# Attention layer on eight cores: three score slots, one bank for the sums, one for auxiliary steps, and the values of two units in one piece

## The chip, the cores and the metric

The kernel runs on all 8 cores of one Trainium2 chip, the same program on each core, with no traffic between them. The time is the device time of the slowest core, in microseconds (us). TensorE, VectorE, ScalarE, GpSimd and the DMA queues of a core work side by side and wait for each other by semaphores.

## What is computed

The input x has 2 sequences of 2048 tokens with 256 channels. Cut to what matters:

```python
def attention(x):                      # 16 heads of 16 channels
    q, k = split(x @ W_attn); v = heads(x)
    y  = softmax(causal(q @ k.T / 4)) @ v
    e  = v[1:] - y[:-1]
    ka = sigmoid(0.02 * (x[:-1] @ W_k2) / 4)
    qa = -leaky_relu(-q[1:] / 4, 0.02)
    y2 = tril(qa @ ka.T) @ e           # shifted by one token
    return (y + y2) @ W_proj
x = x + layernorm(attention(layernorm(x)))
h = silu(xn @ wg.T) * (xn @ wu.T)      # xn = layernorm(x), 768 hidden channels
x = x + layernorm(h @ wd.T)
```

## The kernel before

**Who does what.** Each core owns 512 queries of one sequence. It works through a window of 2048 tokens, in four blocks of 512, so that its own tokens are the last block. For the three earlier blocks it also computes the attention output, since the second, linear attention needs e of every earlier token; of them it keeps a running state. The own block is cut into two stretches of 256 queries. The attention output of each own stretch goes through projection, two layer norms and the feed-forward network.

**Units.** A stretch has four groups of four heads, 20 groups in all. A group is worked through in units, 156 in all: 4, 8 and 12 per group in the first three stretches, 7 and 8 in the own ones. A unit is 128 keys by 512 queries (or twice 128 keys by 256 queries) for four heads. It consists of

- two score halves of two heads each (line 966), written to two banks of PSUM each,
- an exponential per half on ScalarE (line 555), from PSUM to the ring `probs` of three units in SBUF,
- on the diagonal a mask on VectorE (line 754),
- the values (line 983): four heads side by side in column tiles, accumulated in a bank of `o_ps` over the units of the group. VectorE copies it out (line 745) at the end of the group.

**Order on TensorE.** It is written out: for each unit the first score half, the values of two units back (`LAG = 2`), the second score half, and then the auxiliary steps that `schedule()` puts behind this unit. A score half waits until the exponential of two halves before has read its slot. `values` waits for the exponentials, for masks, and for the sums of two groups before to be copied out.

**Auxiliary steps.** `schedule()` lists them by unit; each engine walks through the same list. Those that use a bank: X (transposes of the tokens), S (query and key features), F (the features of W_k2), B (a bound on the scores), T (transposes of the group's output), G (adds to the state), K (transposes), A and Y (the linear attention of an own group), M (its states), P (projection), N, U0 to U5 and D (the feed-forward network). A number behind the letter is the group or the part. ScalarE or VectorE or both read the bank and add to `read[b]`; the next step on the same bank waits for that. Before, the steps take the two banks of `aux_ps` in turn. P and D stay in their bank while VectorE computes moments, an inverse root and the result from it, in several steps (`attended`, `fed`). Steps with a unit below 0 are the opening; those behind unit 155 are the tail, where the last stretch goes through T19, M19, Y19, the projection and the feed-forward network with nothing beside it.

Where the change falls in the schedule, by unit: S steps of three blocks at units 2 to 5, 32 to 35, 60, 61, 64 and 65; Y and A of the same unit at 108, 115, 122, 138, 146 and 154; N behind A at 139; U0 to U5 of the first own stretch at 140, 141, 142, 144, 145 and 146, with T17 at 143, M17 at 145 and Y17 and A at 146; D at 148.

**PSUM before:** `s_ps` 4 banks (two slots), `o_ps` 2, `aux_ps` 2.

## Time and profile before

| | us |
|---|---|
| median of 3 runs | 447.49 |
| lowest and highest | 447.17, 448.74 |
| the profiled execution's own time | 449.08 |
| its span (slowest core, core 1) | 447.3 |
| spans of the eight cores | 441.8 to 447.3 |
| mean granted TensorE clock, core 1 | 0.943 |

The span is the time from the first to the last instruction on the slowest core; the own time of the execution is 1.8 us longer. TensorE's busy time is made of modelled ends, so distances between starts say more than lengths. Opening, attention and tail take about 34, 376 and 37 us of the span.

### The profile page before, as it was taken

To read this page: it belongs to the slowest core of one execution; us is meant where nothing else is said; L and a number is where in the kernel's file an instruction comes from. 1 tells how busy PE (TensorE), PEld (TensorE's weight loads), DVE (VectorE), ACT (ScalarE), POOL (GpSimd) and SP (SyncE) were. 2 spreads that over 40 slices of the span, in tenths; PEclk is the share of its full clock that TensorE was granted. 3 is DMA by queue.
4 is the path that set the end of the run, shared out by engine and by line. 5 is a ranking of instruction groups with operands and counts; after the bars stand their busy time and mean duration, and the time that the engine had idled before them with its cause. 6 is when DMAs were issued, how large, how long until landed. Compare 5 with 4: busy or idle time off the path is not lost.

```text
span 447.3 us, 8976 instructions; the slowest of 8 cores (441.8 to 447.3 us)
## 1 busy us (share of the span) xinstructions
PE 392.5 (88%) x3490; PEld 170.0 (38%) x3490; DVE 224.2 (50%) x594; ACT 304.2 (68%) x372; POOL 60.6 (14%) x74
## 2 busy tenths in 40 slices
PE   7859995999989799899989679999999997998882
PEld 2343342323334223234322124544545453545452
DVE  4682764665452655543643303133324778664545
ACT  1236673688868589778999658898895985583041
POOL 6021040301003111001400001110000003100010
PEclk9986998599999889999999959999999999999998
DMA  6767553002280102304103252311010000000000
GB/s 149 150 186 177 146 156 97 2 1 70 91 182 2 39 1 71 107 1 119 49 21 127 60 121 78 120 31 18 12 40 1 7 3 6 2 25 1 1 1 24
DMA packets 35561, 27.92 MB, mean 62 GB/s; under 512 B 10913, under 2 KB 34722, under 8 KB 35490
## 3 DMA queue, kind: packets, MB, share of 16 engines
q1 hardware_dynamic: 35506, 27.19, 23.1%
q8 instruction: 34, 0.56, 0.5%
q14 instruction: 21, 0.17, 0.1%
HBM read 16.69 MB, written 10.49 MB: 61 GB/s over the span
## 4 chain that ended last, share of the span: by engine, by line
PE 64%; ACT 11%; issue 10%; DVE 10%; DMA 4%; SPq 0%; ACTq 0%; DVEq 0%
PE o_ps L983 23%; PE s_ps L966 15%; ACT probs L555 8%; PE aux_ps L1038 6%; PE aux_ps L1065 4%; PE aux_ps L1046 3%; PE s_ps L1173 2%; PE aux_ps L1056 2%; PE aux_ps L1111 2%; DMA x_block<-in_x 1%; PE aux_ps L1120 1%; DMA q_stack<-parts_dram 1%; DVE e_padded L862 1%; PE aux_ps L1088 1%; DMA parts_dram<-parts_sb 1%
## 5 line engine op out<-in xcount | busy, mean ns | idle before, releaser
L555 ACT ACTIVATE probs<-s_ps 128x1024 f32<-128x1024 f32 (+3 forms) x312 | 273.1, 930 | 64.2 <-PE s_ps L966 62.2
L983 PE MATMUL o_ps<-probs,v_and_one 128*32 128x256 f32 (+3 forms) x1728 | 157.1, 462 | 3.5 <-DVE probs L754 2.6
L966 PE MATMUL s_ps<-q_stack,k_stack 52*128 52x256 f16 (+3 forms) x864 | 116.6, 321 | 26.9 <-issue 15.9
L966 PEld LDWEIGHTS s_ps<-q_stack,k_stack 52*128 52x128 f16 x864 | 33.8, 95 | 154.1 <-ACT probs L555 97.0
L754 DVE TENSOR_TENSOR probs<-probs,causal 128x256 f32<-128x256 f32 x128 | 52.3, 443 | 28.2 <-ACT probs L555 27.7
L983 PEld LDWEIGHTS o_ps<-probs,v_and_one 128*32 128x32 f32 x1728 | 41.8, 111 | 49.6 <-issue 35.7
L502 POOL TENSOR_TENSOR e_padded<-v_next,y_padded 128x256 f32<-128x256 f32 (+1 forms) x20 | 12.8, 642 | 214.2 <-DVE y_padded L769 197.0
L1038 PE MATMUL aux_ps<-xn_t,w_all 128*128 128x512 f32 x64 | 31.5, 618 | 0.2 <-ACT xn_t L573 0.2
L663 DVE SCALAR_TENSOR_TENSOR parts_sb<-aux_ps,part_scale,parts_sb 128x512 f16<-128x512 f32 x16 | 12.0, 750 | 22.7 <-ACT parts_sb L580 22.4
L899 DVE RECIPROCAL ka_exp<-ka_exp 128x256 f32<-128x256 f32 x12 | 20.3, 1724 | 4.8 <-issue 4.8
L580 ACT ACTIVATE parts_sb<-aux_ps,part_scale 128x512 f16<-128x512 f32 x16 | 11.0, 690 | 16.2 <-PE aux_ps L1038 16.2
L745 DVE COPY o_t<-o_ps 128x512 f32<-128x512 f32 (+1 forms) x20 | 11.6, 582 | 20.3 <-PE o_ps L983 20.1
L493 POOL TENSOR_SCALAR ka_tokens<-ka_exp,valid 128x256 f32<-128x256 f32 x16 | 14.7, 924 | 48.7 <-DVE ka_exp L899 32.6
L761 DVE TENSOR_SCALAR inv_sum<-aux_ps 128x16 f32<-128x16 f32 (+1 forms) x20 | 3.4, 171 | 31.7 <-PE aux_ps L1056 31.4
L1065 PE MATMUL aux_ps<-e_padded,ka_tokens 128*128 128x64 f32 x128 | 19.3, 291 | 0.0
L1065 PEld LDWEIGHTS aux_ps<-e_padded,ka_tokens 128*128 128x128 f32 x128 | 16.7, 199 | 3.8 <-issue 3.4
L1046 PE MATMUL aux_ps<-w_all,xn_t 128*128 128x256 f32 x64 | 17.4, 422 | 0.0
L912 DVE SCALAR_TENSOR_TENSOR local_products<-aux_ps,qa_unscale,before 128x512 f32<-128x512 f32 x16 | 12.0, 748 | 10.3 <-PE aux_ps L1079 9.6
L481 POOL TENSOR_SCALAR ka_exp<-ka_exp 128x512 f32<-128x512 f32 x6 | 9.2, 1530 | 53.1 <-ACT ka_exp L593 53.1
L1038 PEld LDWEIGHTS aux_ps<-xn_t,w_all 128*128 128x128 f32 x64 | 10.9, 191 | 11.9 <-issue 10.5
L597 ACT CAST x1n_t_hi<-aux_ps 128x512 f16<-128x512 f32 x2 | 1.2, 586 | 20.6 <-PE aux_ps L1103 20.6
L1046 PEld LDWEIGHTS aux_ps<-w_all,xn_t 128*128 128x128 f32 x64 | 12.8, 208 | 3.1 <-issue 1.1
(128 smaller groups left out, 334.7 us busy)
## 6 DMA issues: line engine op xcount, KB each, us to landing
parts_dram<-parts_sb SPq DMA_DIRECT2D x20, 256.0 KB, 2.9
k_stack<-parts_dram SPq DMA_DIRECT2D x16, 192.0 KB, 3.4
q_stack<-parts_dram SPq DMA_DIRECT2D x16, 192.0 KB, 3.9
parts_dram<-parts_sb SPq DMA_DIRECT2D x20, 128.0 KB, 3.1
x_block<-in_x SPq DMA_DIRECT2D x4, 512.0 KB, 6.3
xn_dram<-xn_block SPq DMA_DIRECT2D x4, 512.0 KB, 4.7
v_next<-xn_dram SPq DMA_DIRECT2D x12, 128.0 KB, 2.5
ka_stack<-parts_dram SPq DMA_DIRECT2D x4, 192.0 KB, 3.4
```

Of the source, the lines that this page charges most:

```text
L493: nc.gpsimd.tensor_scalar(kan[:, n % 2, i], kex[:, i], valid[:, tile:tile + 1], None, ALU.mult).then_inc(kan_ready, 1)
L502: nc.gpsimd.tensor_tensor(e[:, 0:k, :, 0:D], vnext[:, q % 2, 0:k].rearrange("p i (j d) -> p i j d", d=D), y[:, 0:k, :, 0:D], ALU.subtract) ...
L555: nc.scalar.activation(pr[:, unit % PRING, half, :, t0:t1], s_ps[:, 2 * half:2 * half + 2, t0:t1], ACT.Exp, scale=exp_scale).then_inc(prob ...
L663: last = nc.vector.scalar_tensor_tensor(hi_lo[:, s, 1], src, scale, hi_lo[:, s, 0], ALU.mult, ALU.subtract).then_inc(lo_ready, 1)
L754: nc.vector.tensor_tensor(tile, tile, causal[:].unsqueeze(1).to_broadcast([P, 2, P]), ALU.min).then_inc(masked, 1)
L899: nc.vector.reciprocal(kex[:, i], kex[:, i]).then_inc(inverse_ready, 1)
L912: nc.vector.scalar_tensor_tensor(am[:, c], bank.rearrange("p (j t) -> p j t", j=HG), usc[:], before[:].unsqueeze(1).to_broadcast([P, HG, P ...
L966: last = nc.tensor.matmul(s_ps[:, 2 * half + odd, at + t0:at + LEN[q]], ks[of, pair, chunk * P:(chunk + 1) * P], qs[of, pair, OFF[q] + t0: ...
L983: last = nc.tensor.matmul(o_ps[PAD * j:PAD * (j + 1), q % 2, t0:LEN[q]], va[:, chunk, v0:v0 + PAD], pr[:, unit % PRING, j // 2, j % 2, at ...
L1038: last = nc.tensor.matmul(bank, w[:, k, c0:c0 + P], xt[:, k], start=(k == 0), stop=(k == KT - 1))
L1046: last = nc.tensor.matmul(bank[:, i * C:(i + 1) * C], xt[:, k, tok], w[:, k, 0:C], start=(k == 0), stop=(k == KT - 1))
L1065: last = nc.tensor.matmul(bank[:, r * CG:(r + 1) * CG], kan[:, n % 2, c0 + c, m * P:(m + 1) * P], e[:, c, :, 0:D], start=(c == 0), stop=(c ...
```

## The change

- `s_ps` gets six banks: three slots. Score half number k (counted over all units) takes slot k mod 3 and waits for the exponential three halves before.
- `o_ps` and `aux_ps` become one bank each. The values of a group's first unit wait for the copy of the group just before.
- The values are issued in odd units only, those of three and of two units back one behind the other, between the unit's two score halves.
- Auxiliary steps behind units 0 to 155 all use one bank. In the opening and the tail, where the upper score banks are not in use, steps take three banks in turn. The projection of the tail is summed up in a bank of `s_ps`.
- P and D of the first own stretch are copied to SBUF by VectorE, and the moments and the results come from there.

```diff
@@ -64,7 +64,7 @@
 TINY = 1e-30
 
 PRING = 3
-LAG = 2
+SLOTS = 3
 HALF = BLK // 2
 CPH = HALF // P
 
@@ -145,16 +145,31 @@
 BANKLESS = ("L", "R", "V", "E", "Z")
 STEPS = schedule()
 
-USES = [(name, args) for _, name, args in STEPS if name not in BANKLESS]
+
+
+def place_steps():
+    banks, uses, turn = {}, [0] * 3, 0
+    for at, name, args in STEPS:
+        if name in BANKLESS:
+            continue
+        b = 0 if 0 <= at < ALL else turn % 3
+        turn += 1
+        uses[b] += 1
+        banks[name, args] = b, uses[b]
+    return banks
+
+
+PLACES = place_steps()
+OPENING_USES = [max([0] + [use for (at, name, args) in STEPS if at < 0 and name not in BANKLESS for (bank, use) in [PLACES[name, args]] if bank == b]) for b in range(3)]
 
 
 def bank_of(name, *args):
-    return USES.index((name, args)) % 2
+    return PLACES[name, args][0]
 
 
 def use_of(name, *args):
 
-    return USES.index((name, args)) // 2 + 1
+    return PLACES[name, args][1]
 
 
 def steps_after(unit):
@@ -269,11 +284,11 @@
         va = sb("v_and_one", [P, T // P, VROW], F32)
         pr = sb("probs", [P, PRING, 2, 2, BLK], F32)
 
-        s_ps = ps("s_ps", [P, 4, BLK])
-        o_ps = ps("o_ps", [P, 2, BLK])
-        aux = ps("aux_ps", [P, 2, BLK])
-
-        tail_ps = o_ps[:, GROUPS % 2]
+        s_ps = ps("s_ps", [P, 2 * SLOTS, BLK])
+        o_ps = ps("o_ps", [P, BLK])
+        aux_ps = ps("aux_ps", [P, BLK])
+        aux = [aux_ps[:], s_ps[:, 5], s_ps[:, 4]]
+        tail_ps = s_ps[:, 3]
 
 
         x_in = [sem(f"x_in{i}") for i in range(2)]
@@ -291,7 +306,7 @@
         qa_chain, qa_ready = sem("qa_chain"), sem("qa_ready")
         peaks, bound_chain, flag_ready = sem("peaks"), sem("bound_chain"), sem("flag_ready")
 
-        up, read = [sem(f"up{b}") for b in range(2)], [sem(f"read{b}") for b in range(2)]
+        up, read = [sem(f"up{b}") for b in range(3)], [sem(f"read{b}") for b in range(3)]
         scores_up, probs_ready, masked, pv_done, o_read = sem("scores_up"), sem("probs_ready"), sem("masked"), sem("pv_done"), sem("o_read")
         inv_chain, v_in, e_ready = sem("inv_chain"), [sem("v_in0"), sem("v_in1")], sem("e_ready")
         gm_sums, gm_chain, gm_ready, as_in = sem("gm_sums"), sem("gm_chain"), sem("gm_ready"), [sem("as_in0"), sem("as_in1")]
@@ -550,9 +565,10 @@
                     unit = FIRST[q] + u
                     t0, t1 = first_query(q, u) if PACK[q] == 1 else 0, PACK[q] * LEN[q]
                     for half in range(2):
+                        slot = 2 * ((2 * unit + half) % SLOTS)
                         act.wait_ge(scores_up, 2 * unit + half + 1)
                         at_least(act, pv_done, unit - PRING + 1)
-                        nc.scalar.activation(pr[:, unit % PRING, half, :, t0:t1], s_ps[:, 2 * half:2 * half + 2, t0:t1], ACT.Exp, scale=exp_scale).then_inc(probs_ready, 1)
+                        nc.scalar.activation(pr[:, unit % PRING, half, :, t0:t1], s_ps[:, slot:slot + 2, t0:t1], ACT.Exp, scale=exp_scale).then_inc(probs_ready, 1)
 
                 def hidden_high(n, m):
                     act.wait_ge(h_ready, NH * (n - OWN) + m + 1)
...
@@ -742,7 +758,7 @@
                     if q:
 
                         step_up(dve, "T", q - 1)
-                    nc.vector.tensor_copy(ot[:, 0:LEN[q]], o_ps[:, q % 2, 0:LEN[q]]).then_inc(o_read, 1)
+                    nc.vector.tensor_copy(ot[:, 0:LEN[q]], o_ps[:, 0:LEN[q]]).then_inc(o_read, 1)
 
                 def mask(q, u):
                     unit = FIRST[q] + u
@@ -814,20 +830,21 @@
 
                     z = n - OWN
                     tail = n == NS - 1
-                    sums = tail_ps if tail else aux[:, bank_of("P", n)]
+
+                    sums = token_rows(tail_ps) if tail else [x1[:, i, :] for i in range(CPH)]
                     if part == 0:
                         if tail:
                             dve.wait_ge(a_up, 1)
                         else:
-                            step_up(dve, "P", n)
+                            bank, done, use = taken("P", n)
+                            nc.vector.tensor_copy(x1[:].rearrange("p i c -> p (i c)"), bank).then_inc(done, 1)
+                            dve.wait_ge(done, use)
                         dve.wait_ge(own_in, 16)
-                        moments(token_rows(sums), 0, z)
+                        moments(sums, 0, z)
                     elif part == 1:
                         rsqrt(0, z)
                     elif part == 2:
-                        normed(a, token_rows(sums), 0, z, a_normed)
-                        if not tail:
-                            dve.sem_inc(read[bank_of("P", n)], 1)
+                        normed(a, sums, 0, z, a_normed)
                         nc.vector.tensor_tensor(x1[:], x_own[:, z * CPH:(z + 1) * CPH], a[:], ALU.add).then_inc(x1_ready, 1)
                     elif part == 3:
                         dve.wait_ge(x1_ready, z + 1)
@@ -873,15 +890,18 @@
                 def fed(n, part):
 
                     z = n - OWN
-                    bank = aux[:, bank_of("D", n)]
+                    tail = n == NS - 1
+                    src = token_rows(aux[bank_of("D", n)]) if tail else [a[:, i, :] for i in range(CPH)]
                     if part == 0:
-                        step_up(dve, "D", n)
-                        moments(token_rows(bank), 2, z)
+                        bank, done, use = taken("D", n)
+                        if not tail:
+                            nc.vector.tensor_copy(a[:].rearrange("p i c -> p (i c)"), bank).then_inc(done, 1)
+                            dve.wait_ge(done, use)
+                        moments(src, 2, z)
                     elif part == 1:
                         rsqrt(2, z, EPS / (2 * WSCALE) ** 2)
                     else:
-                        normed(a, token_rows(bank), 2, z, f_normed)
-                        dve.sem_inc(read[bank_of("D", n)], 1)
+                        normed(a, src, 2, z, f_normed)
                         nc.vector.tensor_tensor(x1n[:], a[:], x1[:], ALU.add).then_inc(out_ready, 1)
 
                 def step(name, args):
@@ -942,7 +962,7 @@
                         with dve.If(slow > 0):
                             maxima(n)
                     for u in range(UNITS[q]):
-                        if u == LAG and q:
+                        if u == 2 and q:
                             o_evac(q - 1)
                         for name, args in steps_after(FIRST[q] + u):
                             step(name, args)
@@ -956,31 +976,36 @@
             def _(pe):
                 def scores(q, u, half):
                     unit = FIRST[q] + u
-
-                    at_least(pe, probs_ready, 2 * unit + half - 1)
+                    slot = 2 * ((2 * unit + half) % SLOTS)
+
+                    at_least(pe, probs_ready, 2 * unit + half - SLOTS + 1)
+                    if unit == 1 and half == 0:
+                        for b in (1, 2):
+                            pe.wait_ge(read[b], OPENING_USES[b])
                     pair = q % NG * 2 + half
                     for at, chunk in chunks_of(q, u):
                         t0 = first_query(q, chunk) if PACK[q] == 1 else 0
                         for odd in range(2):
                             of = slice(odd * ROW_HALF, odd * ROW_HALF + KROWS)
-                            last = nc.tensor.matmul(s_ps[:, 2 * half + odd, at + t0:at + LEN[q]], ks[of, pair, chunk * P:(chunk + 1) * P], qs[of, pair, OFF[q] + t0:OFF[q] + LEN[q]],
+                            last = nc.tensor.matmul(s_ps[:, slot + odd, at + t0:at + LEN[q]], ks[of, pair, chunk * P:(chunk + 1) * P], qs[of, pair, OFF[q] + t0:OFF[q] + LEN[q]],
                                                     start=True, stop=True)
                     last.then_inc(scores_up, 1)
 
-                def values(q, u):
-                    unit = FIRST[q] + u
+                def values(unit):
+                    q = max(p for p in range(GROUPS) if FIRST[p] <= unit)
+                    u = unit - FIRST[q]
                     pe.wait_ge(probs_ready, 2 * unit + 2)
                     if PACK[q] * u >= DIAG[q]:
                         pe.wait_ge(masked, MASKS[q] + 2 * (PACK[q] * (u + 1) - DIAG[q]))
                     if u == 0:
                         pe.wait_ge(va_ready, min(q // NG, OWN) + 1)
 
-                        at_least(pe, o_read, q - 1)
+                        at_least(pe, o_read, q)
                     for at, chunk in chunks_of(q, u):
                         t0 = first_query(q, chunk)
                         for j in range(HG):
                             v0 = (q % NG * HG + j) * VW
-                            last = nc.tensor.matmul(o_ps[PAD * j:PAD * (j + 1), q % 2, t0:LEN[q]], va[:, chunk, v0:v0 + PAD], pr[:, unit % PRING, j // 2, j % 2, at + t0:at + LEN[q]],
+                            last = nc.tensor.matmul(o_ps[PAD * j:PAD * (j + 1), t0:LEN[q]], va[:, chunk, v0:v0 + PAD], pr[:, unit % PRING, j // 2, j % 2, at + t0:at + LEN[q]],
                                                     start=(chunk == 0), stop=(chunk == CHUNKS[q] - 1), tile_position=(0, PAD * j), skip_group_check=True)
                     last.then_inc(pv_done, 1)
 
@@ -1018,7 +1043,7 @@
                     if name in BANKLESS:
                         return
                     b, use = bank_of(name, *args), use_of(name, *args)
-                    bank = aux[:, b]
+                    bank = aux[b]
 
                     at_least(pe, read[b], use - 1)
                     if name == "X":
@@ -1152,15 +1177,14 @@
                         pe.wait_ge(q_in[g // 2], 32 * n + 32)
                     for u in range(UNITS[q]):
                         scores(q, u, 0)
-                        if u >= LAG:
-                            values(q, u - LAG)
-                        elif q:
-                            values(q - 1, UNITS[q - 1] + u - LAG)
+                        if (FIRST[q] + u) % 2 and FIRST[q] + u > 2:
+                            values(FIRST[q] + u - 3)
+                            values(FIRST[q] + u - 2)
                         scores(q, u, 1)
                         for name, args in steps_after(FIRST[q] + u):
                             step(name, args)
-                for u in range(UNITS[-1] - LAG, UNITS[-1]):
-                    values(GROUPS - 1, u)
+                for unit in (ALL - 2, ALL - 1):
+                    values(unit)
                 for name, args in steps_after(ALL):
                     step(name, args)
                     if name == "T":
@@ -1170,7 +1194,7 @@
                         project(tail_ps, NS - 1, [NG - 1]).then_inc(a_up, 1)
 
                         for i in range(KEEP_WARM):
-                            nc.tensor.matmul(s_ps[:, i % 4], wg[:, 0, 0:P], wg[:, 0, 0:BLK], start=True, stop=True)
+                            nc.tensor.matmul(s_ps[:, i % 3], wg[:, 0, 0:P], wg[:, 0, 0:BLK], start=True, stop=True)
 
 
 def kernel(**inputs):
```

## Rows read from the trace of the kernel before

**Rows 1.** The page: TensorE's busy time, and the group of the exponentials (busy us, mean ns | idle before).

```profile
PE 392.5 (88%) x3490; PEld 170.0 (38%) x3490; DVE 224.2 (50%) x594; ACT 304.2 (68%) x372; POOL 60.6 (14%) x74
...
L555 ACT ACTIVATE probs<-s_ps 128x1024 f32<-128x1024 f32 (+3 forms) x312 | 273.1, 930 | 64.2 <-PE s_ps L966 62.2
```

**Rows 2.** Order of time, quiet units: start us, length us, engine, line, count [idle, releaser].

```profile
309.51 0.39 PE L966 MATMUL s_ps<-q_stack,k_stack 52*128 52x256 f16 x4 [0.27 <-ACT probs L555]
...
311.35 0.39 PE L966 MATMUL s_ps<-q_stack,k_stack 52*128 52x256 f16 x4 [0.19 <-ACT probs L555]
...
311.67 1.07 PE L983 MATMUL o_ps<-probs,v_and_one 128*32 128x256 f32 x16
...
388.03 2.86 ACT L555 ACTIVATE probs<-s_ps 128x1024 f32<-128x1024 f32 x3 [0.30 <-PE s_ps L966]
```

**Rows 3.** Order of time, units 77 to 79, with step G of line 1065.

```profile
217.46 0.61 PE L966 MATMUL s_ps<-q_stack,k_stack 52*128 52x512 f16 x4
...
218.00 1.07 PE L983 MATMUL o_ps<-probs,v_and_one 128*32 128x512 f32 x8
...
219.00 0.39 PE L966 MATMUL s_ps<-q_stack,k_stack 52*128 52x512 f16 x2
...
221.52 1.10 PE L1065 MATMUL aux_ps<-e_padded,ka_tokens 128*128 128x64 f32 x8
...
222.56 0.39 PE L966 MATMUL s_ps<-q_stack,k_stack 52*128 52x512 f16 x2
...
222.99 1.02 ACT L555 ACTIVATE probs<-s_ps 128x1024 f32<-128x1024 f32 x1 [0.33 <-PE s_ps L966]
...
223.88 0.61 PE L966 MATMUL s_ps<-q_stack,k_stack 52*128 52x512 f16 x4
```

**Rows 4.** Order of time, ends of two S steps and their last readers.

```profile
191.88 0.39 PE L966 MATMUL s_ps<-q_stack,k_stack 52*128 52x512 f16 x2
...
192.79 0.75 DVE L663 SCALAR_TENSOR_TENSOR parts_sb<-aux_ps,part_scale,parts_sb 128x512 f16<-128x512 f32 x1 [3.44 <-ACT parts_sb L580]
...
195.43 0.39 PE L966 MATMUL s_ps<-q_stack,k_stack 52*128 52x512 f16 x2
...
197.67 0.74 DVE L663 SCALAR_TENSOR_TENSOR parts_sb<-aux_ps,part_scale,parts_sb 128x512 f16<-128x512 f32 x1
```

**Rows 5.** Order of time, step A behind step Y, and Y's reader.

```profile
320.87 0.28 PE L1079 MATMUL aux_ps<-qa_stack,ka_stack 48*128 48x128 f16 x2
...
321.01 0.42 DVE L920 COPY z_t<-aux_ps 128x256 f32<-128x256 f32 x1 [2.59 <-PE aux_ps L1093]
```

**Rows 6.** Order of time, steps U (line 1111) and D (line 1120).

```profile
363.65 0.39 PE L966 MATMUL s_ps<-q_stack,k_stack 52*128 52x256 f16 x4
...
365.14 0.28 PE L1111 MATMUL aux_ps<-x1n_t_hi,w_gate_sb 128*128 128x256 f16 x1
...
366.12 0.39 PE L966 MATMUL s_ps<-q_stack,k_stack 52*128 52x256 f16 x4
...
366.81 0.42 DVE L866 SCALAR_TENSOR_TENSOR w_int<-aux_ps,y_padded 128x256 f32<-128x256 f32 x1
...
378.83 0.39 PE L1111 MATMUL aux_ps<-x1n_t_hi,w_gate_sb 128*128 128x256 f16 x1 [1.57 <-DVE w_int L866]
...
389.92 0.28 PE L1120 MATMUL aux_ps<-w_down_sb,ka_tokens 128*128 128x256 f16 x1 [0.17 <-DVE w_int L866]
```

**Rows 7.** Windows: start:end, length, busy of PE, PEld, DVE, ACT, POOL, granted clock, DMA.

```profile
150.20:153.00 2.80, 0.08 (x2) 0.00 (x0) 1.76 (x3) 0.39 (x1) 0.00 (x0) 1.00 0.38 110
153.00:159.50 6.50, 6.03 (x36) 1.23 (x38) 4.62 (x4) 4.80 (x5) 2.77 (x3) 0.54 0.06 19
...
378.80:382.70 3.90, 3.87 (x30) 1.79 (x32) 2.41 (x5) 1.41 (x2) 1.07 (x2) 0.56 0.01 4
```

**Rows 8.** Order of time, the tail: the first U's start and D's.

```profile
430.48 0.27 PE L1111 MATMUL aux_ps<-x1n_t_hi,w_gate_sb 128*128 128x256 f16 x1 [1.59 <-DVE x1n_t_lo L845]
...
436.62 0.28 PE L1120 MATMUL aux_ps<-w_down_sb,ka_tokens 128*128 128x256 f16 x1
```

More of the change, by code:

```diff
@@ L568, in steps @@
                         if name != "V":
-                            bank, done = aux[:, bank_of(name, *args)], read[bank_of(name, *args)]
+                            bank, done = aux[bank_of(name, *args)], read[bank_of(name, *args)]
                         if name == "X":
```

2 lines of the change are left out of this document (1 added, 1 removed).

## The prediction

> **What bounds the kernel now.** I read the page's busy shares first [rows 1]: TensorE is busy 88% of the span, and ScalarE's exponentials alone take 273.1 us, with 62.2 us of idle ahead of them that scores ended. An average over stages does not say who sets the pace, so I went to the order of time in the stretches.
>
> In a quiet unit (scores, exponential, values, no auxiliary step) TensorE waits for ScalarE: the first score group of one unit starts 0.27 us late and that of the next 0.19 us late, both released by the exponential, and they start 1.84 us apart [rows 2]. A pair of quiet units takes 3.7 us. Three exponentials in a row take 2.86 us [rows 2], so one costs (2.86 - 1.02)/2 = 0.92 us and a pair 3.66 us. The quiet units stand at ScalarE's pace already.
>
> In a unit with an auxiliary step TensorE sets the pace. [Rows 3] give its prices. Two score halves and the start of the values: 218.00 - 217.46 = 0.54, of which a half ahead of values is 0.32 [rows 2], so a half followed by a half is 0.22. Values of one unit up to the next score half: 219.00 - 218.00 = 1.00. The step G: 222.56 - 221.52 = 1.04. An idle ScalarE starts its exponential 222.99 - 222.56 = 0.43 after the scores start, and works 1.02. The pair around that G ran from 219.00 to 223.88, 4.88 us.
>
> **The change, part by part.** *Values in pairs.* Before, a pair costs TensorE 2 x (0.22 + 0.32 + 1.00) = 3.08. After, it is three halves followed by a half (0.66), one half ahead of values (0.32), values followed by values, and values followed by a half (1.00). No row has values behind values. The bounds are 1.00 (no gain) and 0.86 (a score half of the same 512 columns loses 0.10 of its 0.32 when its own kind follows, and values lose a little more); I take 0.87. A pair is then 2.86, 0.22 less, wherever TensorE sets the pace.
>
> *Three slots.* A score half may start when the exponential three halves earlier has ended. With the two values blocks in one piece the loop closes through it: the first half of the odd unit starts 1.07 after the start of the previous odd unit's second exponential (1.02 and 0.05 for a signal, an estimate); its second half follows 0.32 + 1.87 later; the exponential 0.43 after that. That is 3.69 a pair, against 3.7 measured and 3.66 of ScalarE. So a quiet pair gains nothing. What the slots give is room: TensorE has 0.8 us of idle in such a pair and a short step fits into it. The G pair becomes 2.86 + 0.09 (the half ahead of it) + 1.04 = 4.0, a gain of 0.87.
>
> Gains outside the feed-forward stretch: 25 pairs with two steps or just behind a restart, 0.22 each, -5.5; 8 pairs with G alone, 0.87 each, -7.0; 28 pairs with one other step, between 0 and 0.24 (a T costs little before and nothing after), taken 0.17, -4.8. Sum -17.3, with bounds of -8 (values behind values at 1.00) and -20.
>
> *One auxiliary bank.* During attention every step now waits until the one before it has been read. Between a step of an odd unit and one of the next even unit TensorE has only two score halves, 0.54; between two steps of one unit nothing; from an even to an odd unit it has the values of two units, and no wait is left. The prices are from the end of a step to the end of its last reader:
> S: 191.88 to 192.79 + 0.75, 1.66; with the query features 195.43 to 197.67 + 0.74, 3.0 [rows 4]. Five places (S-S twice, S-F, S-T, S-G): 1.1 + 1.2 + 1.5 + 1.7 + 2.5 = 8.0.
> Y: 320.87 to 321.01 + 0.42, with the signal 0.6 [rows 5]; A behind it in the same unit, five times: 3.0. A's reader on VectorE has 512 columns as S's 0.75 has, about 0.95 with its signals: A-A once, A-G-A, A-P: 2.3.
> T, X, F, B ahead of a step in the next or the same unit: no single row; between Y's 0.6 and S's 1.66, taken 1.1 for T and 0.8 for X and F, less the 0.54. Eight places, 3.9.
> M to Y when M falls in an odd unit: Y needs M's result 0.9 after its end and used to have a values block ahead of it. Four places, 1.3.
> *One bank for the sums.* Groups 13 and 15 start in the middle of a pair, so TensorE stands between the two values blocks until VectorE has copied the sums (0.42 and signals, 0.7 with the drain of the values): twice, 1.4. Elsewhere two units lie between. Behind that wait stand the second score half and so the next exponential.
> Sum of the waits outside the feed-forward stretch: +19.9 (bounds 10, if half of them end inside waits that are there anyway, and 25).
>
> *The feed-forward stretch, units 139 to 149.* U31 takes 366.12 - 365.14 = 0.98. U30 ends at 363.65 and is free again at 366.81 + 0.42, 3.6 us later [rows 6]: ScalarE's exponential, VectorE's sum, a reciprocal and two products. Before, U30 and U31 as well as U31 and U32 overlap on two banks; U33 and U34 already fall on the same bank, and TensorE stands 1.57 ahead of U34 with VectorE as releaser [rows 6]. On one bank all six stand in a chain of 4.6 each, 27.6, with T17 (1.3), M17 (1.3) and Y17 with A (3.3) in it, from U30's start at 362.6: U35 is free at 396.1, A comes in at 1.2, and D starts at 397.3; N behind A adds 0.9, so 398.2. Before, D starts at 389.92 [rows 6]. That is +8.3. The scores and values of eight units fit beside it.
>
> The granted clock: behind 2.8 us in which TensorE was busy 0.08 us it was 0.54 for the next 6.5 us, and behind the gaps around U34 it was 0.56 for 3.9 us [rows 7]: the lower of the two levels, 1.2 GHz, and U34's matmul shows 0.39 against 0.28 of U31 [rows 6]. A U there takes about 0.98/0.56 = 1.75. The chain leaves gaps of up to 3 us after U31 and after U34. It costs between 0 and 5 (each U at 1.75), taken +1.5, since one such stretch is in the time before. The Trainium skill (Perfetto Trace Analysis, Matmul Optimizations) says that the matmul engine scales its power with use and that matmuls should run back to back in batches. The rows agree, and by that rule the pairs of values gain and the chain of U loses.
>
> *Copies of P and D to SBUF.* Two copies of 0.7 on VectorE, half idle there. They free the bank for the next A. With that cover gone they would cost 1.4.
>
> *Opening and tail, three banks.* In the opening the third S waited about 0.25 for its bank: -0.3. In the tail the six U stand 6.14 apart in all [rows 8] against 6 x 0.87 = 5.3 of TensorE: -0.8, with bounds 0 and -0.9. The waits at the starts of stretches (code and branch, "issue") stay.
>
> **Sum.** -17.3 + 19.9 + 8.3 + 1.5 - 0.3 - 0.8 = +11.3. The profiled execution took 449.1 (span 447.3), 1.6 above the median. 449.1 + 11.3 - 1.6 = 458.8. Its own range goes from 452 to 465.
>
> **Rivals.** *The third slot hides the bank waits (faster).* ScalarE stood idle for 62.2 us ahead of exponentials; if it has a half more in hand while TensorE waits for the bank, and the readers come sooner than I count because they no longer queue, only 10 of the 19.9 and 3 of the 8.3 are left: -17.3 + 10 + 3 - 1.1 = -5.4, 442. For it speaks that half of the waits are shorter than one exponential; against it, that TensorE itself is the bound there, and that ScalarE's stock does not give it back its time. It decides when the waits, chain of U included, come to less than 18 us. The Trainium skill (Perfetto Trace Analysis, Optimization Strategy) says that a repeated gap on the engine that should be full can mean too few tiles in PSUM; by it the 0.19 to 0.27 per quiet unit would close, and the trace agrees as to the gap. My loop says it doesn't close. Chance 0.15.
> *Gains and waits cancel (no change).* The chain of U is +4 instead of +8.3 and the waits are 14: 449. Chance 0.08.
> *The low clock holds through the chain.* U at 1.75 six times and the scores and values beside it slow: +5 instead of +1.5, 463 and more. For it speaks 0.56 at a place with shorter gaps. Chance 0.13.
> *The exponential waits for the ring of probabilities.* The odd unit's first exponential needs the values of three units back, which now stand behind its own scores: 1.5 after them instead of 0.43. I count that as covered, with 0.2 to spare. If the signal takes 0.3 longer, each of some 50 pairs loses 0.2: 469. Chance 0.05.
> The forecast has 0.59.
>
> **Chances and range.** A measurement of this kernel tells about 0.5%, 2.2 us, from no change. Faster 0.15, within it 0.08, slower 0.77. The range from 449.5 to 467 leaves out the faster rival and the last one; the bounds of the waits and of the clock reach its ends.
>
> **What would show it.** Right: quiet pairs still at 3.7 from score group to score group; values behind values at 0.87; the rows of auxiliary steps (S, A behind Y, U) with idle time released by VectorE or ScalarE; D starting some 8 us later after the same unit; U's starts 4.6 apart; G and T pairs near 4.0 and 3.7. Wrong: quiet pairs at 3.66 or less with ScalarE unbroken, U's starts under 3.5 apart, or waits ahead of auxiliary steps that add up to under 18 us. The forecast is wrong above all if the unit chain is not set by TensorE where I take it to be.

## The result

| | us | spans of the eight cores | TensorE's mean clock |
|---|---|---|---|
| before, on the same chip | 448.12 (447.17 to 449.59, 4 runs) | 441.8 to 447.3 | 0.943 (core 1) |
| changed | 485.07 (483.98 to 489.5, 4 runs) | 475.3 to 486.6 | 0.914 to 0.933 |
| ratio | 1.084, 95% interval 1.078 to 1.090 | | |

The change costs 37 us; I had forecast 11 and a range that ended at 467. Direction right, size wrong by a factor of three. Disturbed runs are left out of all medians below, and each is set against the kernel before on the same chip. Traces are compared core 1 with core 1, the slowest core of the trace of before; in the changed kernel its span is 482.3. Core 1 is 2.7 to 5.5 us above the other cores before, and not the slowest after, so its growth of 35.0 is less than the mean growth of the eight spans, 37.5; where this matters, the mean is given.

The page of the changed kernel (it shows core 0, the slowest there), groups as in [rows 1], with the values (line 1008) and the copy of the sums (line 761) added:

```profile
PE 390.4 (80%) x3490; PEld 182.7 (38%) x3490; DVE 226.5 (47%) x596; ACT 302.6 (62%) x372; POOL 60.8 (12%) x74
...
L571 ACT ACTIVATE probs<-s_ps 128x1024 f32<-128x1024 f32 (+3 forms) x312 | 270.0, 930 | 96.0 <-PE o_ps L1008 54.9
L1008 PE MATMUL o_ps<-probs,v_and_one 128*32 128x256 f32 (+3 forms) x1728 | 150.7, 479 | 20.2 <-DVE o_t L761 10.4
...
L761 DVE COPY o_t<-o_ps 128x512 f32<-128x512 f32 (+1 forms) x20 | 11.6, 578 | 20.3 <-PE o_ps L1008 20.1
```

No engine does noticeably more. The exponentials still take 930 ns each, as in [rows 1], but wait 96.0 us, where those of core 1 waited 64.2 before. The new name is the copy of the sums, line 761, as the releaser of the values. Core 1's waits, totals, times and longest:

```profile
ACT probs L571 <- PE o_ps L1008: 58.5, 44, 5.0
...
PE o_ps L1008 <- DVE o_t L761: 13.8, 8, 3.7
```

**Where the time is.** The work order repeats every two units, so I took the distance from the second score half of each odd unit to that of the next, 77 pairs, in both traces, and added up the pairs that became shorter and longer. Those of units 138 to 151 (the first feed-forward) stand by themselves, with Y and A of unit 138, which my sum had outside (0.8); pairs within 0.04 us are left out, which is 0.3 us or less in all.

| core 1, us | opening | shorter pairs | longer pairs | feed-forward | after unit 155 | sum |
|---|---|---|---|---|---|---|
| forecast | -0.3 | -17.3 | +19.9 | +9.8 | -0.8 | +11.3 |
| changed kernel | -2.4 | -19.3 | +41.7 | +14.3 | +0.7 | +35.0 |

Two columns missed: the longer pairs by 22 and the feed-forward by 4.5. As means of the eight cores, the changed row is -0.7, -16.7, +39.9, +15.6, -0.6, sum +37.5. (The opening is read to the second score half of unit 1, which starts between 33.4 and 37.9 us in the core 1 traces of this study, in no order with what is changed.)

**The longer pairs.** Order of time on core 1 in units 14 and 15; in the trace before, no values wait for the copy:

```profile
82.27 0.30 PE L1008 MATMUL o_ps<-probs,v_and_one 128*32 128x128 f32 x1 [1.29 <-issue]
...
84.06 3.36 DVE L919 RECIPROCAL ka_exp<-ka_exp 128x256 f32<-128x256 f32 x2 [3.65 <-issue]
...
87.42 0.68 DVE L761 COPY o_t<-o_ps 128x512 f32<-128x512 f32 x1
...
88.24 3.37 PE L1008 MATMUL o_ps<-probs,v_and_one 128*32 128x512 f32 x16 [3.39 <-DVE o_t L761]
...
90.30 1.02 ACT L571 ACTIVATE probs<-s_ps 128x1024 f32<-128x1024 f32 x1 [4.07 <-PE o_ps L1008]
```

The last values of the group are done at 82.57, and VectorE then stands idle until 84.06. But it works its list in order, and two reciprocals of 1.7 us stand ahead of the copy, which starts at 87.42. The values of the next group's first unit stand 3.39 us, and behind them the second score half and so the exponential, 4.07. Pairs with such a boundary are 10.70 long instead of 5.32 (the pair that ends at unit 63), 7.41 instead of 4.07 (unit 27), 6.09 instead of 3.76 (unit 135). The Trainium skill (PSUM — Partial Sum Buffer, Engine vs sequencer instructions) says that the queues of ScalarE, VectorE and GpSimd are strictly first in, first out. By that rule a copy can start only behind everything ahead of it in the list; the trace agrees, with 87.42 for sums that were ready at 82.57.

The gap costs once more. Windows with the columns of [rows 7]:

```profile
88.20:91.60 3.40, 3.36 (x18) 0.74 (x18) 3.17 (x2) 1.02 (x1) 1.31 (x3) 0.56 0.02 5
...
392.80:397.00 4.20, 4.20 (x32) 2.09 (x36) 2.17 (x3) 0.38 (x1) 1.07 (x2) 0.50 0.02 4
```

Behind the 3.39 us the clock is 0.56, and the two values blocks take 3.37, where those of unit 79 below take 1.92. Over the span the clock falls from 0.943 to 0.920. If all that is missing is time at half speed, core 1 spends 2 x 0.057 x 447.3 = 51 us there before and 2 x 0.080 x 482.3 = 77 us after; what these 26 us cost was not isolated.

**What went as forecast.** Quiet units 110 and 111, and units 78 and 79 with G, which answer to [rows 2] and [rows 3]:

```profile
306.47 0.39 PE L990 MATMUL s_ps<-q_stack,k_stack 52*128 52x256 f16 x4
...
308.31 1.91 PE L1008 MATMUL o_ps<-probs,v_and_one 128*32 128x256 f32 x32
310.15 0.97 PE L990 MATMUL s_ps<-q_stack,k_stack 52*128 52x256 f16 x12
```

```profile
236.56 0.96 PE L990 MATMUL s_ps<-q_stack,k_stack 52*128 52x512 f16 x6
237.45 1.10 PE L1090 MATMUL aux_ps<-e_padded,ka_tokens 128*128 128x64 f32 x8
...
238.80 1.92 PE L1008 MATMUL o_ps<-probs,v_and_one 128*32 128x512 f32 x16
...
240.66 0.60 PE L990 MATMUL s_ps<-q_stack,k_stack 52*128 52x512 f16 x4
```

310.15 - 306.47 = 3.68, forecast 3.69 (step A of unit 109 lies in it, and fits); the G pair 4.10, forecast 4.0, before 4.88; two values blocks and the way to the next score 1.84 and 1.86, forecast 0.87 + 1.00.

**The feed-forward chain**, which answers to [rows 6]:

```profile
383.58 0.27 PE L1136 MATMUL aux_ps<-x1n_t_hi,w_gate_sb 128*128 128x256 f16 x1 [1.02 <-DVE x1n_t_lo L862]
...
388.18 0.28 PE L1136 MATMUL aux_ps<-x1n_t_hi,w_gate_sb 128*128 128x256 f16 x1 [1.26 <-DVE w_int L883]
...
392.80 0.39 PE L1136 MATMUL aux_ps<-x1n_t_hi,w_gate_sb 128*128 128x256 f16 x1 [3.04 <-DVE w_int L883]
...
400.18 0.28 PE L1136 MATMUL aux_ps<-x1n_t_hi,w_gate_sb 128*128 128x256 f16 x1 [0.28 <-DVE y_padded L785]
...
406.27 0.28 PE L1136 MATMUL aux_ps<-x1n_t_hi,w_gate_sb 128*128 128x256 f16 x1 [0.51 <-DVEq L810]
...
415.03 0.39 PE L1136 MATMUL aux_ps<-x1n_t_hi,w_gate_sb 128*128 128x256 f16 x1 [0.85 <-DVE local_products L932]
...
421.84 0.28 PE L1145 MATMUL aux_ps<-w_down_sb,ka_tokens 128*128 128x256 f16 x1 [0.51 <-DVE local_products L932]
```

U0 to U1 4.60 and U1 to U2 4.62, as forecast (4.6). With T17, M17, and Y17 with A between them the next are 7.38, 6.09 and 8.76, and D stands 6.81 behind U5: 38.3 from U0 to D, not 34.7; before, 27.2.

In the tail the three banks give 0.9, where I had 0.8: from U0 to D 471.75 - 466.51 = 5.24, against 6.14 in [rows 8]. On core 1 it is given back ahead of it, where 12 matmuls of the projection take 4.44 instead of 2.76. Core 4 shows +0.7 behind unit 155 too; the six others show -0.8 to -1.2, as forecast.

```profile
466.51 0.27 PE L1136 MATMUL s_ps<-x1n_t_hi,w_gate_sb 128*128 128x256 f16 x1 [1.59 <-DVE x1n_t_lo L862]
...
471.75 0.27 PE L1145 MATMUL s_ps<-w_down_sb,ka_tokens 128*128 128x256 f16 x1
```

### The profile page after: what moved, and what is told of

Its sections match the earlier page's. It is cut to its first block, busy times and chain, and to the rows that moved or that the text cites. A ratio compares the mean times of both kernels' runs of the same rounds, so it can differ in the third digit from the quotient of the medians.

```text
span 486.6 us, 8977 instructions; the slowest of 8 cores (475.3 to 486.6 us)
## 1 busy us (share of the span) xinstructions
PE 390.4 (80%) x3490; PEld 182.7 (38%) x3490; DVE 226.5 (47%) x596; ACT 302.6 (62%) x372; POOL 60.8 (12%) x74
## 4 chain that ended last, share of the span: by engine, by line
PE 58%; DVE 14%; ACT 13%; issue 10%; DMA 4%; SPq 0%; DVEq 0%; ACTq 0%
PE o_ps L1008 23%; ACT probs L571 10%; PE s_ps L990 9%; PE aux_ps L1063 6%; PE aux_ps L1090 4%; PE aux_ps L1071 2%; PE s_ps L1197 2%; PE aux_ps L1081 2%; PE aux_ps L1136 2%; ACT parts_sb L596 2%; DVE parts_sb L679 1%; DMA x_block<-in_x 1%; DMA q_stack<-parts_dram 1%; DVE local_products L932 1%; DVE e_padded L879 1%
## 5 line engine op out<-in xcount | busy, mean ns | idle before, releaser
L571 ACT ACTIVATE probs<-s_ps 128x1024 f32<-128x1024 f32 (+3 forms) x312 | 270.0, 930 | 96.0 <-PE o_ps L1008 54.9
L1008 PE MATMUL o_ps<-probs,v_and_one 128*32 128x256 f32 (+3 forms) x1728 | 150.7, 479 | 20.2 <-DVE o_t L761 10.4
L990 PE MATMUL s_ps<-q_stack,k_stack 52*128 52x256 f16 (+3 forms) x864 | 103.2, 319 | 25.2 <-ACT probs L571 13.2
L1008 PEld LDWEIGHTS o_ps<-probs,v_and_one 128*32 128x32 f32 x1728 | 51.8, 116 | 85.3 <-issue 50.0
L517 POOL TENSOR_TENSOR e_padded<-v_next,y_padded 128x256 f32<-128x256 f32 (+1 forms) x20 | 12.9, 643 | 238.4 <-DVE y_padded L785 238.4
L1063 PE MATMUL aux_ps<-xn_t,w_all 128*128 128x512 f32 x52 | 27.5, 653 | 4.0 <-DVEq L682 3.2
L1090 PE MATMUL aux_ps<-e_padded,ka_tokens 128*128 128x64 f32 x126 | 19.8, 301 | 4.7 <-DVEq L682 2.5
L761 DVE COPY o_t<-o_ps 128x512 f32<-128x512 f32 (+1 forms) x20 | 11.6, 578 | 20.3 <-PE o_ps L1008 20.1
L679 DVE SCALAR_TENSOR_TENSOR parts_sb<-aux_ps,part_scale,parts_sb 128x512 f16<-128x512 f32 x13 | 9.7, 749 | 23.4 <-ACT parts_sb L596 23.3
L1090 PEld LDWEIGHTS aux_ps<-e_padded,ka_tokens 128*128 128x128 f32 x126 | 17.1, 208 | 9.1 <-DVEq L682 3.0
L596 ACT ACTIVATE parts_sb<-aux_ps,part_scale 128x512 f16<-128x512 f32 x13 | 8.9, 687 | 13.3 <-PE aux_ps L1063 13.1
L1063 PEld LDWEIGHTS aux_ps<-xn_t,w_all 128*128 128x128 f32 x52 | 9.4, 199 | 15.4 <-issue 8.6
L1081 PE MATMUL aux_ps<-ident_f,o_t 128*128 128x128 f32 x64 | 12.3, 309 | 3.3 <-DVEq L682 1.7
L1071 PE MATMUL aux_ps<-w_all,xn_t 128*128 128x256 f32 x48 | 12.0, 392 | 1.8 <-DVEq L682 1.4
```

Source lines behind the costliest of these rows:

```text
L571: nc.scalar.activation(pr[:, unit % PRING, half, :, t0:t1], s_ps[:, slot:slot + 2, t0:t1], ACT.Exp, scale=exp_scale).then_inc(probs_ready, 1)
L596: nc.scalar.activation(hi_lo[:, s, 0], bank, ACT.Copy, scale=scale_of(s % 2) if name == "S" else KA_UNIT).then_inc(hi_ready, 1)
L990: last = nc.tensor.matmul(s_ps[:, slot + odd, at + t0:at + LEN[q]], ks[of, pair, chunk * P:(chunk + 1) * P], qs[of, pair, OFF[q] + t0:OFF[ ...
L1008: last = nc.tensor.matmul(o_ps[PAD * j:PAD * (j + 1), t0:LEN[q]], va[:, chunk, v0:v0 + PAD], pr[:, unit % PRING, j // 2, j % 2, at + t0:at ...
L1063: last = nc.tensor.matmul(bank, w[:, k, c0:c0 + P], xt[:, k], start=(k == 0), stop=(k == KT - 1))
L1071: last = nc.tensor.matmul(bank[:, i * C:(i + 1) * C], xt[:, k, tok], w[:, k, 0:C], start=(k == 0), stop=(k == KT - 1))
```

## Experiments

**1. One auxiliary bank alone**, in the kernel before, with P and D copied to SBUF as in the change.

```diff
+        b = 0 if 0 <= at < ALL else turn % 2
...
-    return USES.index((name, args)) % 2
...
```

> The kernel before with one auxiliary bank during attention (the opening and the tail keep two in turn), and with the copies of P and D to SBUF that this needs; slots, sums and the order of the values stay. Theory A (late copy of the sums is the larger part of what my sum missed): this part costs what its waits are worth in the old order, where a values block lies between any two units: waits in the same unit about 8, the chain of the U steps about 8 to 11, so +16 to +20 us. Rival B (the auxiliary bank is the larger part, and its readers are later than I priced): +28 us or more, nearly the whole +37. Rival C (clock): the waits themselves are short, but the granted clock of the unit stretches falls to 1.2 GHz in more places than before; then the idle time of TensorE ahead of auxiliary steps is under half of the loss.

477.21, +28.6 (ratio 1.063, 1.057 to 1.069): not the 16 to 20 expected, but the rival of 28 or more, "its readers are later than I priced". It is not nearly the whole loss, though, as experiment 2 shows. By pairs: longer ones +15.6, and +14.9 in the feed-forward. My sum has 18.5 for the waits outside the feed-forward, but in the new order; in this old order, with a values block between any two units, I expected about 8. So both parts came out larger than expected here, and that 15.6 lies near 18.5 confirms nothing.

**2. One bank for the sums alone**, the copy where it was.

```diff
-                        at_least(pe, o_read, q - 1)
+                        at_least(pe, o_read, q)
...
```

> The kernel before with one bank for the sums (the values of a group's first unit wait for the copy of the group just before; the last projection sums up in the bank that is now free); everything else as before. Theory A: VectorE reaches the copy late wherever reciprocals, a layer norm or a feature split stand ahead of it in its queue, so TensorE and with it the exponentials wait several us at about eight group starts, and the granted clock falls behind the longer ones: +10 to +18 us. Rival B: the copy is on time nearly everywhere, 20 groups by under 0.5 us: +2 to +6 us.

490.92, +42.3 (1.095, 1.089 to 1.101), far above the 10 to 18 expected too. That is the whole loss of the change and more, from the part that I had put at 1.4. Core 1's wait:

```profile
PE o_ps L984 <- DVE o_t L746: 28.7, 11, 4.9
```

**3. The copy earlier**, in the changed kernel: ahead of the steps of the next group's second unit instead of its third. Groups 13 and 15 start in the middle of a pair, so there it stays.

```diff
-                        if u == 2 and q:
+                        if q and u == 1 + FIRST[q] % 2:
```

> The changed kernel with one move on VectorE: the copy of a group's sums stands ahead of the steps of the next group's second unit instead of its third (groups 13 and 15 keep it where it was). Theory A: the waits for the copy behind reciprocals, layer norm parts and splits go down from 3 to 4 us to about 1 us each, and with them the low clock behind them: 10 to 16 us less than the changed kernel, near 472. Rival B (auxiliary bank only): 2 to 4 us less, 481 or more.

469.4, +20.8 (1.047, 1.039 to 1.054), near the 472 of the first theory. The line changed gives back 15.7 of 37, and the wait for the copy is gone from core 1's list. By pairs on core 1: -18.6, +20.7, feed-forward +12.9, and in all +11.6. That +11.6 is near my +11.3 by the choice of the core: the mean of the eight cores is -17.1, +22.6, +14.5, in all +18.3. The first two are still near the -17.3 and +19.9 of my sum.

**4. Pairs alone**, in the kernel before (two slots).

```diff
-                        if u >= LAG:
-                            values(q, u - LAG)
...
+                        if (FIRST[q] + u) % 2 and FIRST[q] + u > 2:
+                            values(FIRST[q] + u - 3)
+                            values(FIRST[q] + u - 2)
```

> The kernel before with the values of two units issued together in the odd units, as in the changed kernel; two slots, two banks for the sums and two auxiliary banks stay. With two slots the odd unit's second score half comes 2.19 us after its first and the halves of the next unit wait for exponentials two halves back, so ScalarE is starved once a pair. My pair period for two slots: the first half of the odd unit waits for the second-to-last exponential and not the third-to-last, 0.9 later than with three slots: 3.69 + 0.9 = 4.6 us a quiet pair, so about 25 quiet pairs lose 0.9 and the rest between 0 and 0.9: +20 to +45 us. Rival: the pairs gain TensorE 0.22 each and nothing is starved: -5 to -15 us. This tells what the third slot is worth to the pairs.

489.14, +40.5 (1.091, 1.085 to 1.097), within the 20 to 45 expected. A nearly quiet pair (a step T lies in it) takes 319.56 - 315.13 = 4.43, not 3.7; my period for it was 4.6:

```profile
315.13 0.39 PE L966 MATMUL s_ps<-q_stack,k_stack 52*128 52x256 f16 x4 [0.52 <-ACT probs L555]
...
315.45 1.72 PE L984 MATMUL o_ps<-probs,v_and_one 128*32 128x256 f32 x32
316.65 3.77 ACT L555 ACTIVATE probs<-s_ps 128x1024 f32<-128x1024 f32 x4 [0.66 <-PE o_ps L984]
...
319.56 0.39 PE L966 MATMUL s_ps<-q_stack,k_stack 52*128 52x256 f16 x4 [0.16 <-ACT probs L555]
```

The releaser named is the values block: the exponential waits for the ring. Experiments 9 and 10 ask whether that is the cause.

**5. Three slots without pairs**: experiment 3 with values in every unit, and the copy one unit earlier in groups 13 and 15 too.

```diff
-                        if u == 2 and q:
+                        if q and u == 1:
...
-                        if (FIRST[q] + u) % 2 and FIRST[q] + u > 2:
-                            values(FIRST[q] + u - 3)
+                        if FIRST[q] + u >= 2:
                             values(FIRST[q] + u - 2)
```

> Early copy as in the run before, three slots, one bank for the sums and one auxiliary bank, but the values go back to their old place: those of two units back in every unit. Theory D (the pairs cost more than they give, since they leave only two score halves between the step of an odd unit and that of the next even one, and since the exponential of the odd unit waits for values that wait for other things): the S chains lose their waits of 1.1 each and the ring wait goes, against 0.22 a pair: 459 to 465, below the early copy's 470. Rival (pairs give what I forecast, 0.22 in some 50 pairs): 475 to 481.

462.7, +13.7 (1.030, 1.026 to 1.033). Pairs cost 6.7 here. The shorter pairs come to -19.8 (-17.5 as the mean of the cores, against -17.1 with pairs): the gain I had given to pairs and slots together is there without pairs. Between experiments 3 and 5 the mean of the cores goes from +22.6 to +17.7 in the longer pairs and from +14.5 to +16.3 in the feed-forward, so what pairs cost lies where steps wait, outside the feed-forward.

**6 and 7. The bank of U copied to SBUF** by VectorE, and the products made from there; 6 on experiment 3, 7 on experiment 5.

```diff
+                        kept = a[:].rearrange("p i c -> p (i c)")
+                        nc.vector.tensor_copy(kept, bank).then_inc(done, 1)
...
```

> The early copy, pairs as in the changed kernel, and one more edit: in the feed-forward steps of the first own stretch VectorE first copies U's bank to SBUF (0.7 us) and works from there, so that the bank is free 1.3 us after U's end and not 3.6. If the chain of the one auxiliary bank costs what I forecast there (U's 4.6 apart), six links shorten by 2.3, less what VectorE's own work of 3.6 per U then sets: U's about 3.6 apart, 6 to 9 us less than the early copy, 461 to 464. If the unit stretch is bound by VectorE or by TensorE anyway: under 2 us less, 468.

> Early copy, three slots, values in every unit, and the copy of U's bank: both edits together. If both act where I say, their gains add: 452 to 458, still above the kernel before, because A behind Y and the other waits in one unit stay. Faster than the kernel before (under 446) would mean that the third slot is worth more than I think in the quiet units.

465.5 (1.038, 1.035 to 1.041) and 458.2 (1.021, 1.017 to 1.024). The copy gives back 3.9 and 4.4, less than the 6 to 9 expected, and the runs end 1.5 and 0.2 us above their expectations. Pairs cost 7.3 here.

**8. Two slots, with single banks, early copy, no pairs**: the third slot's counterpart to experiment 5.

> Two slots as before, but one bank for the sums with the early copy and one auxiliary bank, values in every unit (two banks of PSUM lie idle). Against the run without pairs this prices the third slot alone. By my loop a quiet pair is 3.69 to 3.70 either way and the slot only gives room beside short steps (about 0.9 at each G, 0.2 at each T) and behind waits: 8 to 14 us above the run without pairs, 468 to 476. Rival: the third slot is worth nothing while TensorE is the bound: within 2 us of it.

479.35, +30.4 (1.070, 1.066 to 1.072), 3 above the expectation. The third slot is worth 16.7 (479.4 to 462.7), not the 8 to 14 expected; up to 1 of it is the third bank that experiment 5 has in the opening and the tail. By pairs the shorter ones go from -5.4 to -19.8.

**9 and 10. A ring of four units of probabilities**, on experiment 3 (9) and on experiment 4 (10), with a control on experiment 5, whose text is the second.

```diff
-PRING = 3
+PRING = 4
```

> The changed kernel with the early copy (470) and a ring of four units of probabilities instead of three. If the exponentials stand for values through the ring (42.9 of idle released by the values in the trace with three), as one theory has it, most of the loss of the pairs comes back: 458 to 464, and that idle falls below 15. Rival: the pairs cost by delaying the second score half behind two values blocks, which a longer ring doesn't change: 468 to 470.

> Control of the run above: the same without pairs (463), with the ring of four. With values in every unit the exponential's ring wait is for values of three units back, which end one unit earlier: 461 to 464, at most 2 of gain. The difference between this and the run above is what pairs are worth with a long ring: by my forecast's term -17, by the first theory between -3 and +2.

> The kernel before with pairs alone (489) and the ring of four. If the ring is what pairs cost there too (70 of idle in front of exponentials, released by values), it falls to 450 to 465. Rival: with two slots the exponential after a pair of values has no scores to work on; then it stays above 475.

467.2 (1.045, 1.036 to 1.053), 464.1 (1.036, 1.028 to 1.043) and 488.0 (1.090, 1.083 to 1.097), against 469.4, 462.7 and 489.1 with the ring of three. The ring theory, with its 458 to 464 and 450 to 465, falls. The releaser changes, and the time moves by some 2 us at most, within the intervals. Pairs cost 3.1 with the ring of four, by the medians; the spans of the eight cores have 4.2 with it and 3.9 with the ring of three, so a small share of the ring is neither shown nor excluded. Core 1's waits of the exponentials with pairs and slots, first with the ring of three, then of four:

```profile
ACT probs L571 <- PE o_ps L1008: 42.9, 38, 4.7
...
ACT probs L571 <- PE s_ps L990: 28.7, 33, 3.0
```

```profile
ACT probs L571 <- PE s_ps L990: 70.7, 59, 3.6
```

The same pair of experiment 4 with the ring of four takes 320.35 - 315.95 = 4.40:

```profile
315.95 0.39 PE L966 MATMUL s_ps<-q_stack,k_stack 52*128 52x256 f16 x4 [0.52 <-ACT probs L555]
316.27 1.72 PE L984 MATMUL o_ps<-probs,v_and_one 128*32 128x256 f32 x32
317.92 0.61 PE L966 MATMUL s_ps<-q_stack,k_stack 52*128 52x256 f16 x8
...
318.36 3.77 ACT L555 ACTIVATE probs<-s_ps 128x1024 f32<-128x1024 f32 x4 [0.63 <-PE s_ps L966]
319.44 0.39 PE L966 MATMUL s_ps<-q_stack,k_stack 52*128 52x256 f16 x4 [0.90 <-ACT probs L555]
320.35 0.39 PE L966 MATMUL s_ps<-q_stack,k_stack 52*128 52x256 f16 x4 [0.15 <-ACT probs L555]
```

The loop is the score half behind two values blocks: 1.97 from the odd unit's first half to its second (315.95 to 317.92), 0.44 to the exponential, 1.08 until that has ended and the next score has started, 0.91 for one more exponential: 4.40. With three slots the last exponential would drop out of the loop, which leaves 3.49 here, where the diagonal makes two values blocks 1.65 long, and 3.7 with blocks of 1.86. ScalarE's four exponentials of 0.92 take 3.68, so loop and ScalarE can't be told apart in the 3.68 measured.

**11. One bank for the sums with the early copy**, experiment 2 and this line, and **12. the early copy alone**, two banks.

```diff
-                        if u == LAG and q:
+                        if u == 1 and q:
```

> One bank for the sums as in the run before that cost 42, but VectorE copies them behind the first unit of the next group instead of the second. If the place of the copy in VectorE's queue is what costs (first theory), nearly all comes back: 450 to 457, since early copy and one sums bank on top of one auxiliary bank cost only 2. Rival: the missing second bank itself costs, because TensorE must drain between the groups: 475 or more.

> The kernel before with its two sums banks, only the copy one unit earlier. A control: nobody waits for the copy there (three waits of 0.9 in the trace before), so 447 to 450. If it gains more than 2, the earlier copy is a gain of its own and the runs with it flatter the single bank by as much; if it loses, VectorE standing for the last values delays the masks and readers behind it.

449.3, +1.5 (1.002, 0.999 to 1.005), and 446.9, -1.0 (0.997, 0.994 to 0.999), before 447.8; 450 to 457 and 447 to 450 were expected. Against experiment 2 this one line is worth 41 us. Beside the early copy the second bank for the sums is still worth 2.4 by the two medians, with intervals that just touch. The wait of 28.7 is now

```profile
PE o_ps L984 <- DVE o_t L746: 3.1, 3, 1.5
```

**13. A third bank in the tail alone**, the kernel before otherwise.

> The kernel before, and in the tail alone the auxiliary steps take three banks in turn, the third one a bank of s_ps. In the changed kernel the six U of the tail took about 1.0 us less than before. If the third bank alone did that: 0.5 to 1.5 below the kernel before. Rival: the gain came from the order of the steps beside it, or is given back behind the last U, and the time is that of before within its interval.

448.12 against 447.82, 0.9998 (0.997 to 1.003): the gain of 0.5 to 1.5 is not seen in the time. On core 1 the trace shows 5.23 from U0 to D instead of 6.14; 0.9 us is less than the interval resolves.

```profile
430.53 0.27 PE L1124 MATMUL aux_ps<-x1n_t_hi,w_gate_sb 128*128 128x256 f16 x1 [1.59 <-DVE x1n_t_lo L858]
...
435.76 0.27 PE L1133 MATMUL aux_ps<-w_down_sb,ka_tokens 128*128 128x256 f16 x1
```

**14. The freed bank as a third auxiliary bank**: experiment 11, with three auxiliary banks in turn throughout.

```diff
-    return USES.index((name, args)) % 2
+    return USES.index((name, args)) % 3
...
```

> The kernel before with one bank for the sums and the early copy (which together cost 0.2 per cent), and the bank so freed as a third bank of the auxiliary steps, all in turn. One auxiliary bank instead of two cost 28.6, so waits for a bank still stand in the two-bank version, above all in the first feed-forward stretch (1.57 ahead of U34). Expected 442 to 446, 2 to 5 below before. Rival: with two banks the waits are hidden behind scores and values already, and it stays at 447 to 449.

446.1 against 448.8, ratio 0.9958 (0.993 to 0.999), at the edge of the 442 to 446 expected. This and experiment 12 are the two versions that beat both kernels, the kernel before by less than half a per cent by their ratios; between the two the intervals do not tell.

## Why the prediction was wrong

- **The step that failed: "One bank for the sums. ... Elsewhere two units lie between."** I priced the copy at 0.42 and signals and took two units of distance for cover. The distance is TensorE's; what counts is VectorE's list, where reciprocals of 1.7 us (unit 15), parts of S (unit 63) and norms (units 27 and 135) stand ahead of the copy. Where VectorE was free, at groups 13 and 15, TensorE stands 0.64 each, near the 0.7 of my sum. Measured: 42.3 alone (experiment 2), 15.7 inside the changed kernel (experiment 3), and 1.5, within the interval of no change, when the copy stands one unit earlier (experiment 11). I had named what queues behind TensorE's wait, and not what queues ahead of the instruction it waits for.
- **"Values in pairs. ... 0.22 less, wherever TensorE sets the pace."** The size of a block was right (0.87), and single pairs with a plain step do get shorter by 0.24. But experiment 5 has the same -19.8 without pairs, and time goes up by 6.7 with them: the sign is opposite to my term's, though back-to-back matmuls spoke for it. What pairs save in a block they lose, as I read it, by holding back the second score half: the first wait in the odd unit is then paid by the exponential too. Experiments 9 and 10 show that it isn't the ring. That it is the score half is argued from the loop of 4.40; no run moves that half by itself. Which steps pay the 6.7 wasn't isolated either.
- **"Three slots": right in its parts.** The loop of 3.69, the G pair and the room for a step are as forecast. (Four exponentials of 0.92 are 3.68, not the 3.66 that I wrote, so a quiet pair couldn't have told my loop from ScalarE's pace.) The slot is worth 16.7 (experiments 5 and 8). The quiet pairs stay at 3.68, as my loop says; what gains is the room for steps. The Trainium skill (Perfetto Trace Analysis, Optimization Strategy) says that a gap that repeats on the engine that should be full can mean too little PSUM for the next tile. By it a slot gains, and the runs agree with 16.7, but the gain isn't where that gap was. The bank taken from the auxiliary steps for it costs 28.6.
- **"One auxiliary bank", the waits outside the feed-forward: right as a sum, in part by luck.** With the copy early the longer pairs come to +20.7 (+22.6 as the mean of the cores) for my 19.9. Of the single prices, A behind Y in the same unit had 0.6 and shows 0.7 to 0.8. But without pairs +16.8 is still there (experiment 5), where I counted on a values block to hide the waits, and experiment 1 has +15.6 where I expected 8.
- **The feed-forward chain, 8.3 and 1.5 for the clock: too small.** Measured +14.3. The 4.6 per U held where nothing lies between two U; the steps between the U, on the same bank, and the way to D cost 3.6 more than my single prices (around T17 1.5, around Y17 with A 0.9, ahead of D 1.0, around M17 0.2). Which queue lengthened them wasn't isolated. The whole of it, +14.9, is there with one auxiliary bank alone (experiment 1), so it isn't the pairs.
- **The clock.** Priced for the chain of U alone. Two of the six U show 0.39 at their start, as taken. What I left out is that a wait at a group's boundary can lower the clock of the blocks behind it: 0.56 behind the 3.39 us.
- **The rivals.** That exponentials wait for the ring (0.05) is what the waits view shows, 58.5 us. As the main cause it is refuted. The faster rival was wrong: longer pairs and chain come to 56 us, and with the copy early to 34, over the 18 from which it decides. Gains and waits didn't cancel, and the low clock didn't hold through the chain of U: two of six.

Together, in this order of undoing the parts: 15.7 for the copy, 6.7 for the pairs and 13.7 for three slots against single banks, 36 of the 37. That 13.7 is near my 11.3 is luck: experiment 5 has no pairs, which my 11.3 counts on, and its feed-forward is +16.3 as the mean of the cores, where I had 9.8. Nor do the prices add up in another order: one auxiliary bank, one bank for the sums and pairs cost 28.6, 42.3 and 40.5 each by itself, 111 in all, and 37 together with the third slot.

## What to carry to other kernels

A second buffer may only be covering for an instruction that stands late in another engine's list. Before one is taken away, look up what stands ahead of the instruction that frees it, on its engine, and move that instruction first; here one line was worth 41 us in the kernel before and 16 in the changed one. And a part's price holds only beside the other parts it was measured with. And a releaser in the waits view is what came last: when the ring was made longer the same idle time got another name, so a cause needs the run in which it is removed.

## What the runs showed of the hardware

- The granted clock was 0.56 in the 3.4 us that followed 3.39 us without a matmul, and 0.50 behind a gap of 3.04: 16 matmuls of 512 columns took 3.37 us behind the first gap and 1.92 in unit 79. So that wait of 3.4 us cost about 5 (3.39 + 3.37 - 1.92 = 4.84).
- Two values blocks in column tiles, one right behind the other, took 1.84 to 1.86 up to the next score half, where one took 1.00 [rows 3]: 0.14 to 0.16 saved in two blocks, and none of it is left in the time of the kernel.
